# Attention and feed-forward phases of one kernel put in one block, chunks interleaved with the last attention stages, and TensorE fed products of zeros in the first tile

## The chip, the cores and the metric

One core of a Trainium2 chip runs the kernel. The metric is device time in microseconds (us), lower is better. The engines are PE (TensorE; PEld is its weight load), DVE (VectorE), ACT (ScalarE), POOL (GpSimd) and SP (SyncE, which issues the DMAs here). Each has its own in-order program; they wait for each other by semaphores.

## The reference

```python
x = x + xattn(_layernorm(x), ctx, ctx)       # x, ctx: (32, 128, 512) f32; 16 heads, causal mask, softmax
x = x + ffn(_layernorm(x), w_gate, w_up, w_down)

def ffn(x, w_gate, w_up, w_down):            # w_gate, w_up: (2048, 512), w_down: (512, 2048)
    gate = q_act(x) @ q_w(w_gate).T
    up = q_act(x) @ q_w(w_up).T
    inter = silu(gate) * up                  # (.., 2048)
    return q_act(inter) @ q_w(w_down).T
# q_act, q_w: block quantization over 32 values: a power of two from the largest magnitude of the
# block, each value rounded to a tiny float at that scale and clipped
```

## The kernel before

The 4096 rows are 32 tiles of 128 rows (`TILES`). The kernel has two phases, each a block of its own with a barrier between them: `attention_phase` and `ffn_phase`.

**The attention phase** is software-pipelined by `steps` (L144). Every engine hands it a list of (lag, stage); in step s it runs each stage of the list, in the list's order, on tile s - lag. For a tile n, step n + 6 (`SCORE`) has the scores (`scores` L375, `turned_scores` L394, `subtract_maxima` L419, maxima on DVE L712, exponentials on ACT L524), steps n + 7 and n + 8 the products with the values (`weigh` L437, 16 in each half of a tile), step n + 8 (`OUT`) the division by the sums on DVE (L726, L731), the residual add on POOL (`add_attention` L640) and the statistics on DVE (L739). From step n + 12 on the normalised tile `h` is quantized for the second phase: `hidden` on ACT (L532) at lag 12, `round_hidden` on POOL (L647) at 13, `widen` on ACT (L539) at 14, clamp and scale on DVE (L784, L790) at 15, transposes on PE and the copy into `hT` on ACT (L460, L550) at 17. Beside this each even step starts one block of 128 rows of the three weights (16 blocks): loaded, quantized on DVE and POOL, transposed on PE (`turn_weights` L451) and copied by ACT (L561) into `gateT`, `upT`, `downT`. Tile 31 has its scores in step 37; steps 38 to 48 hold only what remains of the last tiles and weight blocks. The transposes of hidden tiles and of weights share one PSUM bank (`turn16`), so that each waits for ACT's copy of the one before it.

**The feed-forward phase** works through 128 chunks (`CHUNKS`): 4 chunks of 512 inner columns for each tile, pipelined by `chunks` (L868) in the same way. For chunk c PE makes the gate and up products (`products` L927, 8 matmuls of 512 columns) in slot c, the transposes of the quantized chunk (`turn_chunk` L935) in slot c + 5 and the down products (`down` L945, 4 matmuls) in slot c + 6. ACT has Silu (L958, slot c + 1), the factor (L964), the widening (L971) and the copy out of the transposes (L978); POOL the rounding to fp8 (L989); DVE in slot c + 1 the product `inter` (L1003), maxima (L1009), exponents (L1023) and inverses (L1038), and in slot c + 4 clamp (L1016) and scale `iq` (L1031); every fourth chunk it adds the residual (L1047) and SP stores the tile (L1061). `products(c)` waits for `inter` of chunk c - 2, since the two PSUM banks of each product alternate.

The tensors of a phase are allocated in that phase; `x1`, `hT` and the three transposed weights span both.

Of the kernel before, what the change touches and what calls it, by code (L numbers as in the profile page):

```python
# [25 lines left out]

# [14 lines left out]
P = 128  # L41
# [63 lines left out]
ABSORB = 2.0 ** 100  # L105

# [6 lines left out]
def build(nc, x, ctx_in, w_gate, w_up, w_down, identity, out):  # L113
# [4 lines left out]
    with ExitStack() as whole:  # L118
        def tensors(stack):
            def sb(name, shape, dt):  # L120
                return stack.enter_context(nc.sbuf_tensor(name, shape, dt))

            def ps(name, shape, dt):
                return stack.enter_context(nc.psum_tensor(name, shape, dt))

            def sem(name):
                return stack.enter_context(nc.semaphore(name))
            return sb, ps, sem

# [9 lines left out]
        attention_phase(nc, tensors, x_rows, ctx_rows, w_gate, w_up, w_down, identity,  # L139
                        x1, hT, gateT, upT, downT, ident, identb)  # L140
        ffn_phase(nc, tensors, out_rows, x1, hT, gateT, upT, downT, identb)
# [23 lines left out]
def attention_phase(nc, tensors, x_rows, ctx_rows, w_gate, w_up, w_down, identity,  # L165
                    x1, hT, gateT, upT, downT, ident, identb):
    with ExitStack() as stack:  # L167
# [9 lines left out]
        minus_half = sb("minus_half", [P, 2], F32)  # L177

# [51 lines left out]

        ident_in = sem("ident_in")
        identb_ready = sem("identb_ready")
        consts_ready = sem("consts_ready")
# [54 lines left out]

        TURN_ORDER = ((0, W_TURN0), (1, W_TURN1), (2, W_TURN2))
# [5 lines left out]
        def turns_until(step):  # L295

            return sum(2 * p + lag + (kind == 1) <= step for p in range(TILES // 2) for kind, lag in TURN_ORDER)

# [7 lines left out]
        def _(sp):  # L306
# [24 lines left out]
            def load_weights(n):  # L331
# [6 lines left out]
                sp.dma_start(wraw[:, 2, :], down_v[i // NK, i % NK]).then_inc(w_in, 16)  # L338
# [6 lines left out]
            steps([(0, load_next_x), (LOAD_CTX, load_next_ctx), (W_LOAD, load_weights)])  # L345

        @block.tensor
        def _(pe):
            pe.wait_ge(identb_ready, 3)
# [8 lines left out]
            def turn_q(n):  # L358
# [5 lines left out]
                mm.then_inc(q_turned, 1)  # L364

            def turn_k(n):
# [6 lines left out]
                mm.then_inc(k_turned, 1)  # L373

# [44 lines left out]
            def subtract_maxima(n):  # L419
# [6 lines left out]
                mm.then_inc(st_done, 1)  # L426

# [27 lines left out]
            def turn_hidden(n):  # L455
# [3 lines left out]
                for k in range(NK):  # L459
# [3 lines left out]

            steps([(SCORE, scores), at(W_TURN2, turn_weights, 2), (TURN_Q, turn_q), at(WEIGH, weigh, 0),
                   at(W_TURN0, turn_weights, 0), (TURN_K, turn_k), (SCORE, turned_scores),
                   (SCORE, mask_turned), (SCORE, turn_maxima), (TURN_H, turn_hidden),
                   (SCORE, subtract_maxima), at(WEIGH, weigh, 1), at(W_TURN1, turn_weights, 1)])

        @block.scalar
        def _(act):  # L470
# [81 lines left out]
            def copy_weights(n, kind):  # L552
# [6 lines left out]
                else:  # L559
                    to = downT[:, i % NK * NK:(i % NK + 1) * NK, i // NK * P:(i // NK + 1) * P]  # L560
                nc.scalar.activation(to, turnw.rearrange("p (k c) -> p k c", k=NK),  # L561
                                     ACT.Copy).then_inc(tw_free, 1)

# [3 lines left out]
                   (TURN_H, copy_hidden), (SCORE, exponentials), at(W_TURN1, copy_weights, 1)])  # L567

        @block.gpsimd
        def _(pool):  # L570
# [101 lines left out]
            def round_weights_back(n, kind):  # L672
                if n % 2:
# [5 lines left out]

            steps([(OUT, add_attention), at(W_BACK2, round_weights_back, 2), (ROUND_H, round_hidden),  # L680
# [4 lines left out]
                   at(W_ROUND, round_weights_back, 1), (INV_ROOT, inverse_root), (MASKS, more_masks)])  # L685

        @block.vector
        def _(dve):
            nc.vector.memset(amax[:, :, :], 0.0).then_inc(edge_ready, 1)
# [159 lines left out]
            def scale_weights(n):  # L849
                if n % 2:  # L850
# [7 lines left out]

            steps([(OUT, reciprocals), (OUT, weigh_outputs), (SHIFT2, shifts2), (SCORE, maxima),
# [5 lines left out]
                   (W_SCALE, scale_weights)])  # L865


def chunks(stages):  # L868

    last = max(lag for lag, _ in stages)
    for step in range(CHUNKS + last):
        for lag, stage in stages:
            if 0 <= step - lag < CHUNKS:
                stage(step - lag)


def ffn_phase(nc, tensors, out_rows, x1, hT, gateT, upT, downT, identb):
    with ExitStack() as stack:  # L880
        sb, ps, sem = tensors(stack)
        sg = sb("sg", [P, 2, D], F32)
        inter = sb("inter", [P, 2, D], F32)
        amax = sb("famax", [P, 2, NB], F32)
        powr = sb("fpowr", [P, 2, NB], I32)
        inv = sb("finv", [P, 2, NB], I32)
        fac = sb("ffac", [P, 3, NB], BF16)
        z8 = sb("fz8", [P, 3, D], FP8)
        zb = sb("fzb", [P, 2, D], BF16)
        iq = sb("iq", [P, IQ, D], BF16)  # L890
        iT = sb("iT", [P, IT, D], BF16)
        y = sb("y", [P, 2, D], F32)

        g_ps = ps("g_ps", [P, 2, D], F32)
        u_ps = ps("u_ps", [P, 2, D], F32)
        t_ps = ps("t_ps", [P, 2, 2 * D], BF16)
        y_ps = ps("y_ps", [P, 2, D], F32)

        gate_ready = sem("gate_ready")
        up_ready = sem("up_ready")  # L900
        silu_ready = sem("silu_ready")
        inter_ready = sem("inter_ready")
        amax_ready = sem("amax_ready")
        powr_ready = sem("powr_ready")
        inv_ready = sem("inv_ready")
        fac_ready = sem("fac_ready")
        z_ready = sem("fz_ready")
        zb_ready = sem("zb_ready")
        clamped = sem("clamped")
        iq_ready = sem("iq_ready")  # L910
        t_ready = sem("t_ready")
        iT_ready = sem("iT_ready")
        down_done = sem("down_done")
        y_free = sem("y_free")
        out_done = [sem(f"out_done{u}") for u in range(2)]

        block = stack.enter_context(nc.Block())

        @block.tensor
        def _(pe):  # L920
            def products(c):
                tile, m, s = c // CH, c % CH, c % 2
                cols = slice(m * D, (m + 1) * D)
                wait(pe, inter_ready, c - 1)
                for w, to, done in ((gateT, g_ps, gate_ready), (upT, u_ps, up_ready)):
                    for k in range(NK):
                        mm = nc.tensor.matmul(to[:, s, :], hT[:, tile, k * P:(k + 1) * P],  # L927
                                              w[:, k, cols], start=(k == 0), stop=(k == NK - 1))
                    mm.then_inc(done, 1)

            def turn_chunk(c):
                pe.wait_ge(iq_ready, c + 1)
                wait(pe, iT_ready, c - 1)
                for k in range(NK):
                    mm = nc.tensor.transpose(t_ps[:, c % 2, k * P:(k + 1) * P],  # L935
                                             iq[:, c % IQ, k * P:(k + 1) * P], identb[:, :])
                mm.then_inc(t_ready, 1)

            def down(c):
                tile, m = c // CH, c % CH  # L940
# [144 lines left out]
```

## Time and profile before

| | us |
|---|---|
| median of 3 runs (lowest, highest) | 762.77 (761.08, 763.21) |
| the profiled execution: its own time | 761.58 |
| its span in the trace | 759.8 |
| mean granted TensorE clock, as a share of full speed | 0.962 |
| busy in the span: PE, DVE, ACT, POOL | 701.1, 633.0, 534.7, 444.6 |
| first gate product of the second phase starts | 389.09 |

The trace's rows give start and duration in us from the span's start. Matmul ends are modelled: of a run of matmuls the distance from one start to the next is what PE takes for it. A row of a stretch gives its length, the busy time of each engine with the number of instructions, the granted TensorE clock (1.00 is 2.4 GHz, 0.50 is 1.2 GHz), the share of the DMA engines and GB/s.

### The profile page before, as it was taken

Reading aid. Unit: us, or ns where it says so; the run is one execution under the profiler, and the core shown is the slowest. Engines: PE = TensorE matmul, PEld = TensorE weight load, DVE = VectorE, ACT = ScalarE, POOL = GpSimd, SP = SyncE. Lnnn points to the kernel's source line nnn. Section 1 sums busy time; section 2 is a strip of 40 time slices with the busy share of each in tenths; the row PEclk is TensorE's granted clock in tenths of the full one; section 3 lists DMA queues with packets and bytes.
Section 4 is the critical chain, followed back from the end, with each engine's and each line's share of the span. In section 5 each row is a group of like instructions: output and inputs, shape, how many; then the busy total and the mean of one; then the engine's idle time right before and its main releaser. Section 6 shows DMA issues by size and latency. Waiting matters only on the chain. (4 is left out here: it accounts for less than half of the span.)

```text
span 759.8 us, 22822 instructions
## 1 busy us (share of the span) xinstructions
PE 701.1 (92%) x8800; PEld 480.3 (63%) x8800; DVE 633.0 (83%) x1426; ACT 534.7 (70%) x887; POOL 444.6 (59%) x451
## 2 busy tenths in 40 slices
PE   3899999999999999997469999999999999999996
PEld 3788888888888888887334444444444444454442
DVE  4388899999999999999558888888888888888886
ACT  4345676767776766775777877787787777777776
POOL 4567788788887888878424434444444444444442
PEclk9799999999999999999569999999999999999999
DMA  5212233323321341210000000000000000000001
GB/s 183 99 47 91 92 100 99 99 73 100 99 73 61 96 121 36 73 58 3 0 1 1 28 29 19 25 29 23 21 30 28 16 28 29 15 29 29 15 28 43
DMA packets 20988, 39.28 MB, mean 52 GB/s; under 512 B 2320, under 2 KB 2448, under 8 KB 20880
## 3 DMA queue, kind: packets, MB, share of 16 engines
q1 hardware_dynamic: 20880, 37.82, 15.1%
q8 instruction: 70, 1.15, 0.6%
q14 instruction: 38, 0.31, 0.1%
HBM read 29.43 MB, written 8.39 MB: 50 GB/s over the span
## 5 line engine op out<-in xcount | busy, mean ns | idle before, releaser
L989 POOL TENSOR_TENSOR fz<-inter,finv 128x512 fp8e4<-128x512 f32 x128 | 151.0, 1180 | 216.9 <-DVE finv L1038 216.9
L971 ACT ACTIVATE fzb<-fz 128x512 bf16<-128x512 fp8e4 x128 | 144.1, 1126 | 0.0
L437 PE MATMUL o_ps<-vals,pT 128*128 128x33 f32 x1024 | 128.0, 281 | 14.1 <-issue 14.1
L437 PEld LDWEIGHTS o_ps<-vals,pT 128*128 128x128 f32 x1024 | 123.3, 197 | 20.4 <-issue 16.6
L1003 DVE TENSOR_TENSOR inter<-sg,u_ps 128x512 f32<-128x512 f32 x128 | 88.0, 688 | 56.9 <-ACT sg L958 49.6
L927 PE MATMUL g_ps<-gateT,hT 128*128 128x512 bf16 x512 | 132.2, 381 | 1.2 <-PEq L167 0.9
L927 PE MATMUL u_ps<-upT,hT 128*128 128x512 bf16 x512 | 132.0, 380 | 0.0
L978 ACT ACTIVATE iT<-t_ps 128x512 bf16<-128x512 bf16 x128 | 76.4, 597 | 78.6 <-PE t_ps L935 78.6
L945 PE MATMUL y_ps<-downT,iT 128*128 128x512 bf16 x512 | 131.2, 379 | 0.0
L1009 DVE TENSOR_REDUCE famax<-inter 128x16 f32<-128x512 f32 x128 | 87.8, 686 | 4.4
L927 PEld LDWEIGHTS g_ps<-gateT,hT 128*128 128x128 bf16 x512 | 49.9, 98 | 62.2 <-issue 2.0
L927 PEld LDWEIGHTS u_ps<-upT,hT 128*128 128x128 bf16 x512 | 50.3, 98 | 61.1 <-issue 1.1
L712 DVE TENSOR_REDUCE tops<-s_ps 128x8 f32<-128x1024 f32 x64 | 75.2, 1217 | 14.9 <-PE s_ps L390 14.9
L524 ACT ACTIVATE pT<-s_ps 128x1024 f32<-128x1024 f32 x64 | 62.0, 1021 | 29.8 <-PE s_ps L424 29.8
L958 ACT ACTIVATE sg<-g_ps 128x512 f32<-128x512 f32 x128 | 74.8, 585 | 3.0 <-PE g_ps L927 3.0
L658 POOL TENSOR_TENSOR wy<-wraw,winv 128x512 f32<-128x512 f32 x48 | 50.8, 1105 | 33.3 <-DVE wfac L817 33.3
L945 PEld LDWEIGHTS y_ps<-downT,iT 128*128 128x128 bf16 x512 | 44.7, 98 | 30.5 <-ACT iT L978 0.3
L935 PEld LDWEIGHTS t_ps<-identb,iq 128*128 128x128 bf16 x512 | 38.7, 98 | 36.2 <-DVE iq L1031 8.2
L1031 DVE TENSOR_TENSOR iq<-fzb,ffac 128x512 bf16<-128x512 bf16 x128 | 56.9, 445 | 0.7 <-issue 0.3
L935 PE MATMUL t_ps<-identb,iq 128*128 128x128 bf16 x512 | 49.6, 219 | 3.9 <-DVE iq L1031 3.8
L640 POOL TENSOR_TENSOR x<-x,attn 128x512 f32<-128x512 f32 x32 | 40.5, 1266 | 8.1 <-DVE attn L731 8.1
L424 PE MATMUL s_ps<-nT,picks 32*128 32x128 f32 x1024 | 37.5, 283 | 6.9 <-ACT nT L518 4.0
(97 smaller groups left out, 1255.4 us busy)
## 6 DMA issues: line engine op xcount, KB each, us to landing
x<-x_dram SPq DMA_DIRECT2D x32, 256.0 KB, 2.7
ctx<-ctx_dram SPq DMA_DIRECT2D x32, 256.0 KB, 2.9
out_dram<-y SPq DMA_DIRECT2D x32, 256.0 KB, 2.0
wraw<-w_gate_dram SPq DMA_DIRECT2D x16, 256.0 KB, 3.5
wraw<-w_up_dram SPq DMA_DIRECT2D x16, 256.0 KB, 3.8
wraw<-w_down_dram SPq DMA_DIRECT2D x16, 256.0 KB, 4.6
ident<-identity_dram SPq DMA_DIRECT2D x1, 64.0 KB, 1.8
```

The costliest lines, as they stand in the source:

```text
L437: mm = nc.tensor.matmul(outputs[:, head // HO, head % HO, :], pT[:, (n * 2 + half) % HALVES, r, g, :], vals[:, u, head, :], start=True, st ...
L524: nc.scalar.activation(pT[:, (n * 2 + half) % HALVES, :, :, :], s_ps[:, half * 2:half * 2 + 2, :, :], ACT.Exp).then_inc(exp_done, 1)
L712: nc.vector.tensor_reduce(tops[:, half * 2:half * 2 + 2, :, 0], s_ps[:, half * 2:half * 2 + 2, :, :], AX, ALU.max, negate=True).then_inc(m ...
L927: mm = nc.tensor.matmul(to[:, s, :], hT[:, tile, k * P:(k + 1) * P], w[:, k, cols], start=(k == 0), stop=(k == NK - 1))
L935: mm = nc.tensor.transpose(t_ps[:, c % 2, k * P:(k + 1) * P], iq[:, c % IQ, k * P:(k + 1) * P], identb[:, :])
L945: mm = nc.tensor.matmul(y_ps[:, tile % 2, :], iT[:, c % IT, k * P:(k + 1) * P], downT[:, m * NK + k, :], start=(m == 0 and k == 0), stop=( ...
L958: nc.scalar.activation(sg[:, s, :], g_ps[:, s, :], ACT.Silu).then_inc(silu_ready, 1)
L971: nc.scalar.activation(blocks_last(zb[:, s, :]), z8[:, c % 3, :].rearrange("p (b j) -> p j b", b=NB), ACT.Copy).then_inc(zb_ready, 1)
L978: nc.scalar.activation(iT[:, c % IT, :], t_ps[:, c % 2, 0:D], ACT.Copy).then_inc(iT_ready, 1)
L989: nc.gpsimd.tensor_tensor(z8[:, c % 3, :].rearrange("p (b j) -> p b j", b=NB), inter[:, s, :].rearrange("p (b j) -> p b j", b=NB), inv[:, ...
L1003: nc.vector.tensor_tensor(inter[:, s, :], sg[:, s, :], u_ps[:, s, :], ALU.mult).then_inc(inter_ready, 1)
L1009: nc.vector.tensor_reduce(amax[:, s, :], inter[:, s, :].rearrange("p (b j) -> p b j", b=NB), AX, ALU.max, apply_absolute_value=True).then_ ...
```

## The change

`steps` now takes a second list, the chunk stages, and both phases are one block without a barrier. The first chunk slot lies at the end of step 37 (`CHUNK_STEP`), behind all of that step's other stages. Steps 37 to 40 get 1, 3, 2 and 4 slots (`FEW`) behind their other stages; from step 41 on each step has 8 slots (`PER_STEP`), and what is due of the attention phase is dealt out over the 8, ahead of the slot's chunk stages. The feed-forward tensors are now views of attention tensors that are done: `sg`, `inter`, `y` in `pT`; `fzb`, `fz8` in `qT`; `iq`, `iT` in `kT`; the small ones in `ctx`; the gate and up products in the banks of `s_ps`, the down products in `o_ps`, the chunk's transposes in the bank `turn` alone up to chunk 74 (`TAIL`), then in `turn` and `turn16` by turns. First uses wait for the last attention reader. Since the last weight blocks are not ready at step 37, the order of the first 8 chunks is changed (`PLACES`) and the blocks of `w_down` are loaded in another order. PE begins with 22 products of zeros (128x128 by 128x512, into a bank that nothing reads then), and issues 3, 4, 3 and 5 more behind `turn_q(0)`, `turn_k(0)`, `turn_q(1)` and `subtract_maxima(0)`.

```diff
+CHUNK_STEP = 37
+CHUNK_LAGS = 7
+FEW = (1, 3, 2, 4)
+PER_STEP = 8
+TAIL = sum(FEW) + (TILES + TURN_H - CHUNK_STEP - len(FEW)) * PER_STEP
+PLACES = ((0, 0), (0, 1), (0, 2), (1, 0), (1, 1), (1, 2), (0, 3), (1, 3))
...
-def steps(stages):
-    last = max(lag for lag, _ in stages)
-    for step in range(TILES + last):
-        for lag, stage in stages:
-            if 0 <= step - lag < TILES:
+def steps(stages, chunk_stages):
+    for step in range(CHUNK_STEP + len(FEW) + ceil((CHUNKS + CHUNK_LAGS - sum(FEW)) / PER_STEP)):
+        due = [(lag, stage) for lag, stage in stages if 0 <= step - lag < TILES]
+        slots = range(slots_until(step - 1), slots_until(step))
+        spread = len(slots) == PER_STEP
+        if not spread:
+            for lag, stage in due:
                 stage(step - lag)
+        for i, chunk in enumerate(slots):
+            if spread:
+                for lag, stage in due[i * len(due) // PER_STEP:(i + 1) * len(due) // PER_STEP]:
+                    stage(step - lag)
+            for lag, stage in chunk_stages:
+                if 0 <= chunk - lag < CHUNKS:
+                    stage(chunk - lag)
...
-                sp.dma_start(wraw[:, 2, :], down_v[i // NK, i % NK]).then_inc(w_in, 16)
+                sp.dma_start(wraw[:, 2, :], down_v[i % NK, i // NK]).then_inc(w_in, 16)
...
+            def fill(count):
+                for _ in range(count):
+                    nc.tensor.matmul(o_ps[:, 0, :], zeros[:, 0:P], zeros, start=True, stop=True)
+            pe.wait_ge(zeros_ready, 1)
+            fill(22)
             pe.wait_ge(identb_ready, 3)
...
                 mm.then_inc(q_turned, 1)
+                if n < 2:
+                    fill(3)
...
                 mm.then_inc(k_turned, 1)
+                if n == 0:
+                    fill(4)
...
                 mm.then_inc(st_done, 1)
+                if n == 0:
+                    fill(5)
...
+            def products(c):
+                (tile, m), s = place(c), c % 2
+                cols = slice(m * D, (m + 1) * D)
+                if c == 0:
+                    pe.wait_ge(exp_done, TILES * 2)
+                if tile == 0:
+                    pe.wait_ge(tw_free, turns_before((m + 1) * NK - 1, 1) + 1)
+                if m == 0:
+                    pe.wait_ge(th_free, tile + 1)
+                wait(pe, inter_ready, c - 1)
...
+            def turn_chunk(c):
+                pe.wait_ge(iq_ready, c + 1)
+                wait(pe, iT_ready, c if t_bank(c - 1) == t_bank(c) else c - 1)
...
+                if c == 0:
+                    act.wait_ge(pv_done, TILES * 2 - 2)
...
+                  [(0, products), (5, turn_chunk), (6, down)])
```

The order of the instructions on PE, from the last scores of tile 31 to where the second phase begins. In the kernel before (L437 is `weigh`, L451 `turn_weights`, L460 `turn_hidden`, L927 `products`):

```order
L424 MATMUL s_ps<-nT,picks 128x128 x16
L437 MATMUL o_ps<-vals,pT 128x33 x16
L451 MATMUL turn<-identb,wM 128x128 x4
L460 MATMUL turn<-identb,hq 128x128 x4
L437 MATMUL o_ps<-vals,pT 128x33 x8
L451 MATMUL turn<-identb,wM 128x128 x8
L460 MATMUL turn<-identb,hq 128x128 x4
L451 MATMUL turn<-identb,hT 128x128 x4
L460 MATMUL turn<-identb,hq 128x128 x4
L451 MATMUL turn<-identb,hT 128x128 x8
L460 MATMUL turn<-identb,hq 128x128 x32
L167 UNCONDITIONAL_BRANCH
```

All products stand behind the last of the 11 groups of transposes of hidden tiles. In the changed kernel, PE from the same place on (L534 is `weigh`, L548 `turn_weights`, L557 `turn_hidden`, L573 `products`, L585 `turn_chunk` whose chunk lies in `kT`; steps 38 and 39 end with the rows x4 of L573):

```order
L534 MATMUL o_ps<-vals,pT 128x33 x8
L573 MATMUL s_ps<-gateT,hT 128x512 x4
L573 MATMUL s_ps<-upT,hT 128x512 x4
L534 MATMUL o_ps<-vals,pT 128x33 x8
L548 MATMUL turn<-identb,wM 128x128 x4
L557 MATMUL turn<-identb,hq 128x128 x4
L534 MATMUL o_ps<-vals,pT 128x33 x8
L548 MATMUL turn<-identb,wM 128x128 x4
...
L573 MATMUL s_ps<-upT,hT 128x512 x4
L585 MATMUL turn<-identb,kT 128x128 x4
L548 MATMUL turn<-identb,hT 128x128 x4
L557 MATMUL turn<-identb,hq 128x128 x4
```

Products of chunk 0 now stand between the two halves of `weigh` of different tiles, and ten chunks' products stand ahead of step 41. On POOL, before (L640 is `add_attention`, L647 `round_hidden`):

```order
L640 TENSOR_TENSOR x<-x,attn 128x512
L677 TENSOR_TENSOR hT<-hT,wy 128x512
L647 TENSOR_TENSOR z<-h,inv 128x512
L632 TENSOR_SCALAR spread<-mv 128x2
L635 TENSOR_TENSOR rstd<-spread,minus_half 128x2
L640 TENSOR_TENSOR x<-x,attn 128x512
L647 TENSOR_TENSOR z<-h,inv 128x512 x2
```

and in the changed kernel (L811 `add_attention`, L818 `round_hidden`, L855 the rounding of a chunk, whose `fz8` is shown as `qT`):

```order
L811 TENSOR_TENSOR x<-x,attn 128x512
L848 TENSOR_TENSOR hT<-hT,wy 128x512
L818 TENSOR_TENSOR z<-h,inv 128x512
L803 TENSOR_SCALAR spread<-mv 128x2
L806 TENSOR_TENSOR rstd<-spread,minus_half 128x2
L855 TENSOR_TENSOR qT<-pT,ctx 128x512 x3
L811 TENSOR_TENSOR x<-x,attn 128x512
L818 TENSOR_TENSOR z<-h,inv 128x512
L855 TENSOR_TENSOR qT<-pT,ctx 128x512 x2
```

The residual add of tile 31 now stands behind the rounding of chunks 0, 1 and 2. ACT's program holds two table loads in both kernels, the second ahead of the first Silu.

## Rows read from the trace of the kernel before

**Rows 1.** The page, part 1: busy time, share and instructions of each engine.

```profile
PE 701.1 (92%) x8800; PEld 480.3 (63%) x8800; DVE 633.0 (83%) x1426; ACT 534.7 (70%) x887; POOL 444.6 (59%) x451
```

**Rows 2.** Stretches: length, PE, PEld, DVE, ACT, POOL busy; clock, DMA share, GB/s.

```profile
200.00:300.00 100.00, 92.45 (x1910) 83.38 (x1902) 96.53 (x183) 69.16 (x105) 83.07 (x86) 0.97 0.28 87
...
600.00:700.00 100.00, 100.00 (x570) 49.59 (x569) 82.70 (x224) 78.69 (x143) 42.62 (x36) 1.00 0.06 23
...
26.00:28.00 2.00, 2.00 (x14) 1.88 (x10) 1.76 (x2) 0.72 (x2) 0.00 (x0) 0.50 0.00 0
...
355.70:361.45 5.75, 3.85 (x26) 3.64 (x26) 4.28 (x12) 1.43 (x2) 5.58 (x6) 0.68 0.00 0
...
364.70:370.20 5.50, 1.61 (x13) 0.86 (x10) 4.07 (x12) 4.10 (x6) 3.04 (x3) 0.50 0.00 0
370.20:372.00 1.80, 0.87 (x7) 0.64 (x8) 1.77 (x7) 1.01 (x2) 1.63 (x3) 0.50 0.00 0
```

**Rows 3.** Timeline of PE, tiles 0 to 3: start, duration, instruction, [idle before <-releaser].

```profile
8.94 1.09 PE L362 MATMUL turn<-ident,qn 128*128 128x128 f32 x4 [8.94 <-ACT qn L492]
...
10.81 1.09 PE L371 MATMUL turn<-ident,ctx 128*128 128x128 f32 x4 [0.78 <-ACT qT L498]
...
13.52 2.05 PE L390 MATMUL s_ps<-kT,qT 32*128 32x128 f32 x32
...
24.07 2.12 PE L390 MATMUL s_ps<-kT,qT 32*128 32x128 f32 x32
...
38.19 1.16 PE L390 MATMUL s_ps<-kT,qT 32*128 32x128 f32 x32
39.28 0.66 PE L362 MATMUL turn<-ident,qn 128*128 128x128 f32 x4
39.77 1.87 PE L437 MATMUL o_ps<-vals,pT 128*128 128x33 f32 x16
...
47.88 0.38 PE L390 MATMUL s_ps<-kT,qT 32*128 32x128 f32 x4
```

**Rows 4.** Timeline between the two phases, and chunk 10's first product.

```profile
352.12 1.94 ACT L524 ACTIVATE pT<-s_ps 128x1024 f32<-128x1024 f32 x2 [0.75 <-PE s_ps L424]
...
356.82 2.74 PE L437 MATMUL o_ps<-vals,pT 128*128 128x33 f32 x16 [2.87 <-issue]
...
389.05 1.28 ACT L958 ACT_TABLE_LOAD   x1 [0.27 <-PEq L167]
...
412.68 1.03 PE L927 MATMUL g_ps<-gateT,hT 128*128 128x512 bf16 x4
```

**Rows 5.** Timeline of one slot of the second phase, all engines.

```profile
602.55 1.03 PE L927 MATMUL g_ps<-gateT,hT 128*128 128x512 bf16 x4
...
603.15 0.43 DVE L1031 TENSOR_TENSOR iq<-fzb,ffac 128x512 bf16<-128x512 bf16 x1
...
603.29 1.19 POOL L989 TENSOR_TENSOR fz<-inter,finv 128x512 fp8e4<-128x512 f32 x1 [1.62 <-DVE finv L1038]
...
604.13 0.69 DVE L1003 TENSOR_TENSOR inter<-sg,u_ps 128x512 f32<-128x512 f32 x1 [0.56 <-ACT sg L958]
604.27 0.39 PE L935 MATMUL t_ps<-identb,iq 128*128 128x128 bf16 x4
...
604.70 0.60 ACT L978 ACTIVATE iT<-t_ps 128x512 bf16<-128x512 bf16 x1 [0.60 <-PE t_ps L935]
...
605.19 1.13 ACT L971 ACTIVATE fzb<-fz 128x512 bf16<-128x512 fp8e4 x1
...
605.36 1.03 PE L927 MATMUL g_ps<-gateT,hT 128*128 128x512 bf16 x4
```

**Rows 6.** Timeline of DVE, two products of chunks a full slot apart.

```profile
397.78 0.69 DVE L1003 TENSOR_TENSOR inter<-sg,u_ps 128x512 f32<-128x512 f32 x1
...
399.93 0.68 DVE L1003 TENSOR_TENSOR inter<-sg,u_ps 128x512 f32<-128x512 f32 x1
```

**Rows 7.** The instructions of L1031: duration ns min/median/max, first and last start.

```profile
L1031 DVE TENSOR_TENSOR iq<-fzb,ffac x128: 420/426/1274, 399.6 to 753.9; 128x512 bf16<-128x512 bf16 x128
```

More of the change, by code:

```diff
@@ L25 @@
 from contextlib import ExitStack
+from math import ceil
 import numpy as np
@@ L137, in build, with slots_until, place @@
         identb = sb("identb", [P, P], BF16)
[L139 to L151 removed]
+        layers(nc, tensors, x_rows, ctx_rows, out_rows, w_gate, w_up, w_down, identity,
+               x1, hT, gateT, upT, downT, ident, identb)
+def slots_until(step):
+    late = step - CHUNK_STEP + 1
+    if late <= len(FEW):
+        return sum(FEW[:max(late, 0)])
+    return sum(FEW) + (late - len(FEW)) * PER_STEP
+def place(c):
+    return PLACES[c] if c < len(PLACES) else (c // CH, c % CH)
+def steps(stages, chunk_stages):
[5 more added lines that the diff above has]
+            for lag, stage in due:
+                stage(step - lag)
+        for i, chunk in enumerate(slots):
[5 more added lines that the diff above has]
+                    stage(chunk - lag)
 def at(lag, stage, *which):
@@ L287, in attention_phase @@
         wq_ready = sem("wq_ready")
+        gate_ready = sem("gate_ready")
+        up_ready = sem("up_ready")
+        silu_ready = sem("silu_ready")
+        inter_ready = sem("inter_ready")
+        famax_ready = sem("famax_ready")
+        fpowr_ready = sem("fpowr_ready")
+        finv_ready = sem("finv_ready")
+        ffac_ready = sem("ffac_ready")
+        fz_ready = sem("fz_ready")
+        fzb_ready = sem("fzb_ready")
+        fzb_clamped = sem("fzb_clamped")
+        iq_ready = sem("iq_ready")
+        t_ready = sem("t_ready")
+        iT_ready = sem("iT_ready")
+        down_done = sem("down_done")
+        y_free = sem("y_free")
+        out_done = [sem(f"out_done{u}") for u in range(2)]
         TURN_ORDER = ((0, W_TURN0), (1, W_TURN1), (2, W_TURN2))
@@ L344, in _, with store @@
             load_ctx(1)
-            steps([(0, load_next_x), (LOAD_CTX, load_next_ctx), (W_LOAD, load_weights)])
+            def store(c):
+                tile, m = place(c)
+                u = tile % 2
+                if m != CH - 1:
+                    return
+                sp.wait_ge(y_free, tile + 1)
+                sp.dma_start(out_rows[tile * P:(tile + 1) * P, :], y[:, u, :]
+                             ).then_inc(out_done[u], 16)
+            steps([(0, load_next_x), (LOAD_CTX, load_next_ctx), (W_LOAD, load_weights)],
+                  [(0, store)])
+            for u in range(2):
+                sp.wait_ge(out_done[u], 16 * TILES // 2)
         @block.tensor
         def _(pe):
+            def fill(count):
[3 more added lines that the diff above has]
+            fill(22)
             pe.wait_ge(identb_ready, 3)
@@ L857, in scale_weights, with multiply @@
                                         ).then_inc(wq_ready, 1)
+            def multiply(c):
+                s = c % 2
+                dve.wait_ge(silu_ready, c + 1)
+                dve.wait_ge(up_ready, c + 1)
+                if c == 0:
+                    dve.wait_ge(pv_done, TILES * 2 - 1)
+                wait(dve, fz_ready, c - 1)
+                nc.vector.tensor_tensor(inter[:, s, :], sg[:, s, :], u_ps[:, s, :], ALU.mult
+                                        ).then_inc(inter_ready, 1)
@@ new lines, in inverses, with add_up @@
+            def inverses(c):
+                s = c % 2
+                dve.wait_ge(fpowr_ready, c + 1)
+                nc.vector.tensor_scalar(finv[:, s, :], fpowr[:, s, :], -1.0, INV_BITS, ALU.mult,
+                                        ALU.add).then_inc(finv_ready, 1)
+            def add_up(c):
+                tile, m = place(c)
+                u = tile % 2
+                if m != CH - 1:
+                    return
+                dve.wait_ge(down_done, c + 1)
+                wait(dve, out_done[u], tile // 2 * 16)
+                nc.vector.tensor_tensor(y[:, u, :], y_ps[:, u, :], x1[:, tile, :], ALU.add
+                                        ).then_inc(y_free, 1)
```

292 lines of the change are left out of this document (116 added, 176 removed).

## The prediction

> **What bounds the kernel now.** I read the page's busy times first, then the stretches, then the timeline at three places. PE is busy for 701.1 of 759.8 us and DVE for 633.0 [rows 1], but such means join three regimes. In the attention phase PE and DVE are both over 92% busy [rows 2]. In the second phase PE alone is full: 100.00 of 100, with DVE at 82.70, ACT at 78.69 and POOL at 42.62 [rows 2]. One slot there is 605.36 - 602.55 = 2.81 us, from one gate product to the next; DVE idles 0.56 and ACT 0.60 in it [rows 5]. 128 slots make 360 us, which the change leaves as they are. Between the two regimes lies the third, the tail of the attention phase: the last exponentials end at 352.12 + 1.94 = 354.06, and the second phase begins at 389.05 with a table load [rows 4]. In these 35 us PE does little (3.85 of 5.75, 1.61 of 5.50, 0.87 of 1.80) at a granted clock of 0.68 and then 0.50 [rows 2]. The fourth place is the start: PE does nothing until 8.94 [rows 3].
>
> **The start.** Before, the four transposes at 8.94 and those at 10.81 take 1.09, and the scores at 13.52 take 2.05; the same work takes 0.66 and 1.16 at 39.28 and 38.19 [rows 3]. If the products of zeros have brought the clock to 2.4 GHz by 8.9, the path to the first maxima is shorter by 0.43 + 0.43 + 0.89, and about 0.25 for the masks ahead of the scores: 2.0. The clock then fell again: 0.50 at 26 to 28 [rows 2], after an idle stretch behind the first `subtract_maxima`. From tile 1's scores to tile 2's it is 38.19 - 24.07 = 14.1 us, and to tile 3's from there 9.7; one `weigh` half at full clock is 1.87 [rows 3]. I take a step at full clock as 10.4, between 9.7 and the first one's 10.55, so 3.7 more. Together **-5.8**. The cost of the feeding: a 512-column product takes 0.215 at full clock (four in 0.86) and twice that at half, so 22 take between 4.7 and 9.5 us; begun near 1 us (DVE has only to fill 128x512 zeros first) they end by 8.9 if the clock rises after some of them. If it never rose they would end at 10.6 and delay the path by 1.6. The later groups of 3 to 5 take 0.65 to 1.1; the gap behind `turn_q(0)` is 0.78 [rows 3]. I cost them at nothing; what hides them are the waits for ACT's copies, and if a copy is not the later one, it is 0.1 each. Bounds: 1.6 lost to 6.4 gained. The attention steps after this are what they were, so the gain is passed on whole.
>
> **The handover.** I follow the changed order by the old trace's clock times, without the 5.8.
> - Chunk 0's products (1.73, two groups of four) start at 354.1 and fill the idle 2.87 ahead of `weigh` at 356.82 [rows 4]. With PE fed there the clock should hold, and two halves of `weigh` are 1.87 each rather than 2.74 and more. Between them stand three groups of transposes with ACT's copies (0.60) and one widening (1.13) [rows 5], each waiting for the one before in the shared bank: the up-weight copy ends near 362.8.
> - Only now ACT loads the Silu table (1.28) and makes the first Silu (0.6): DVE's first `inter` is at 364.8, 3.4 us after its own work of step 38 ended (4.28 busy in 355.70 to 361.45 [rows 2]). PE has chunk 1 behind it and waits 1.5 us.
> - DVE: three slots without clamp and scale, 2.15 [rows 6] less 0.4 each, end at 370.1. Then step 39's stages, 5.5 us of DVE [rows 2]. The POOL add of tile 31 now stands behind the rounding of chunk 2 (1.19 [rows 5]), and DVE's statistics behind the add: 0.6 more, so 376.2. Then `inter` of chunk 3 (0.7), for which chunk 5's products wait: PE idles some 5 us, from 371.9 to 376.9.
> - Step 40: behind chunk 5's products (1.73) come the first `turn_chunk`, its copy 0.60, a widening 1.13, a factor 0.2, `hidden` 0.8, then weight, hidden and weight transposes, each behind a copy of 0.60 and one widening. Chunk 6 is tile 0's last quarter (`PLACES`), and waits for the last up-weight copy: 385.2. Four slots of 2.81 later chunk 10 starts: 396.4. Before it was 412.68 [rows 4], so 16.3 earlier.
> - That is at full clock. An idle of 2.87 there was followed by a clock of 0.50 for 30 us [rows 2, 4]; one of 5 will likely do the same. At 1.2 GHz products 5 and 6 cost 1.7 more each and the rest of the stretch 1.4: chunk 10 at 401.2, 11.5 earlier. I take 399.5, nearer to the half clock: 13.2.
>
> **Steps 41 to 48.** PE has 9 more groups of four transposes, 0.22 each (604.27 to the next product [rows 5]), on the path since PE is full: +2.0. ACT gets 0.8 + 1.13 + 0.6 in eight slots that have 8 x 0.60 idle, DVE 1.8 to 3.5 against 8 x 0.56, POOL one rounding against 8 x 1.62 [rows 2, 5]: nothing, hidden under PE's 2.81. A stage that makes ACT late by 1.13 stays harmless as `down` needs a copy that ended 1.8 us earlier; without that cover it would cost its own length. The same margin covers the single transposes bank: the copy at 604.70 ends at 605.3, the next transposes are at 607.1. The end of the kernel and the DMAs (w_down's blocks in another order, the same sizes) do not change.
>
> Handover and steps: -13.2 + 2.0 = **-11.2**. Bounds: 9.5 (half clock through) to 29. The latter is PE without any idle: ten products 17.3, five `turn_chunk` 1.1, four `down` 3.5, attention's remains 5.5 (two halves of `weigh`, eight groups of transposes), from 354.1 to 381.5, so 31.2 less 2.0.
>
> **The sum**, against the profiled execution's 761.58: 761.6 - 5.8 - 11.2 = **744.6**. The median of the runs shown is 762.8, 1.2 above it; I leave that as part of the range.
>
> **The Trainium skill** has a rule against mixing the phases. The scale `iq` takes 0.42 at best and 1.27 at worst [rows 7]; normally it starts at 603.15, just ahead of POOL's rounding at 603.29 [rows 5]. SBUF — State Buffer, section "SBUF: two separate sides", says that VectorE (two SBUF inputs or a 2-port mode) and GpSimd share a port pair by an exclusive lock, which the first to start holds for the whole instruction. By that rule, the trace agrees. Applied to every slot, it would make the third rival below; I take that the order inside a slot is unchanged, so it strikes only once or twice in eight slots.
>
> **The rivals.**
> - *A short handover*: DVE is not 5 us late at chunk 3 and ACT's chain at step 40 overlaps more than I let it; the clock then holds. For it: durations in the timeline overlap by 0.1 at each change of instruction. Against: three engines in order wait for each other in a ring. It gives 18 to 29 with steps' cost paid, so 727 to 738, say 735. Chance 0.22.
> - *The fed clock does not hold*: it falls in tile 1 as before, since the gaps ahead of the exponentials remain; only 2.0 or less of the 5.8 comes, or the handover has another wait of a few us. 748 to 757, say 750. For it: PE still idles for the two halves of the exponentials. Chance 0.21.
> - *Slower: POOL ahead of DVE.* If the dealt stages shift the two so that POOL's rounding starts first, `iq` and the clamp each wait for it: 2.15 + 0.85 + 0.85 = 3.85 per slot against PE's 2.81. It is slower from 17 / 1.04 = 16 slots on; over the 64 slots of steps 41 to 48 it gives 744.6 + 67 = 811, and with `iq` alone (3.0, 0.19 each) 757. Against: DVE starts each slot's `iq` right behind the inverses on which POOL waits. Chance 0.04.
> - *No change*: the tail's chains, not the barrier, hold the chunks back until step 41, and the start gains nothing: within 2.3 of 762. Chance 0.02.
> - The forecast, 739 to 748: 0.51.
>
> **How the numbers follow.** The range 735 to 753 takes in the forecast, the middle of the short handover and most of the second rival. A measurement can tell 0.3%, 2.3 us, from no change. Faster: 0.51 + 0.22 + 0.21 = 0.94; same 0.02; slower 0.04.
>
> **What would show it.** At the start: four transposes near 8.9 in 0.66, a clock of 1.00 throughout 20 to 36, tile 2's scores near 32.4 instead of 38.19. At the handover: chunk 0's products within 0.2 of the last exponentials; PE idle ahead of chunk 5's products, ended by `inter`; chunk 10 at about 393.7 on the new span (399.5 less 5.8); a clock of 0.50 for some us there. Later: slots of 2.81 with PE at 100%, `iq` mostly 0.43. Wrong: if slots of steps 41 to 48 are over 2.9, if PE's wait there is for a copy of ACT or for `iq`, or if the first transposes start after 9.2.

## The result and the profile after

The changed kernel takes 753.99 us (median of 4 runs, 753.07 to 754.38) against 762.99 us of the kernel before measured with it: ratio 0.9879, 95% interval 0.9847 to 0.9912. It is 9.0 us faster where 17 were forecast, and lies 1 us outside the range of 735 to 753. The profiled execution took 754.38 us, with this span and busy time on the page:

```profile
span 752.3 us, 22927 instructions
...
PE 707.8 (94%) x8837; PEld 475.8 (63%) x8837; DVE 641.3 (85%) x1427; ACT 533.7 (71%) x887; POOL 445.7 (59%) x451
```

**The start** answers to [rows 3]; columns as there:

```profile
1.17 7.83 PE L436 MATMUL o_ps<-hT 128*128 128x512 bf16 x22 [1.17 <-DVE hT L870]
8.83 0.60 PE L453 MATMUL turn<-ident,qn 128*128 128x128 f32 x4
...
12.31 1.13 PE L485 MATMUL s_ps<-kT,qT 32*128 32x128 f32 x32
...
21.83 1.16 PE L485 MATMUL s_ps<-kT,qT 32*128 32x128 f32 x32
...
31.52 1.16 PE L485 MATMUL s_ps<-kT,qT 32*128 32x128 f32 x32
```

The 22 products last until the first transposes start at 8.83; these take 0.60 instead of 1.09. The scores of tile 1 take 1.16 instead of 2.12. The steps of tiles 0 and 1 are 9.5 and 9.7 us instead of 10.55 and 14.1.

**The handover** answers to [rows 4]:

```profile
346.20 1.94 ACT L665 ACTIVATE pT<-s_ps 128x1024 f32<-128x1024 f32 x2 [0.75 <-PE s_ps L519]
...
348.20 1.04 PE L573 MATMUL s_ps<-gateT,hT 128*128 128x512 bf16 x4 [0.16 <-ACT pT L665]
...
359.60 0.69 DVE L1048 TENSOR_TENSOR pT<-pT,s_ps 128x512 f32<-128x512 f32 x1 [4.06 <-ACT pT L711]
...
371.34 1.04 PE L573 MATMUL s_ps<-gateT,hT 128*128 128x512 bf16 x4 [3.38 <-DVE pT L1048]
...
377.53 0.59 PE L557 MATMUL turn<-identb,hq 128*128 128x128 bf16 x4 [2.65 <-ACT gateT L702]
...
394.34 1.03 PE L573 MATMUL s_ps<-gateT,hT 128*128 128x512 bf16 x4
```

Chunk 0 starts at 348.20, 0.06 behind the last exponentials; chunk 5 waits 3.38 us for `inter` of chunk 3 (the wait in brackets names L1048, which is `inter`); the transposes at 377.53 wait 2.65 us for a copy of ACT; chunk 10 starts at 394.34, where the forecast had about 393.7. The stretches (length, PE, PEld, DVE, ACT, POOL busy, clock) answer to [rows 2]:

```profile
20.00:30.00 10.00, 8.99 (x196) 7.56 (x195) 4.75 (x7) 4.94 (x8) 5.72 (x9) 1.00 0.26 79
...
350.00:360.00 10.00, 8.40 (x53) 6.04 (x52) 4.49 (x12) 5.01 (x7) 5.41 (x6) 0.76 0.00 0
360.00:370.00 10.00, 7.17 (x34) 2.92 (x32) 8.26 (x24) 6.91 (x13) 5.39 (x5) 0.90 0.01 2
370.00:380.00 10.00, 4.71 (x24) 2.44 (x24) 6.34 (x19) 4.75 (x8) 4.23 (x5) 0.62 0.00 1
380.00:390.00 10.00, 9.69 (x38) 4.25 (x39) 4.38 (x12) 4.89 (x10) 2.37 (x2) 0.70 0.00 0
```

**The sum by stretches.** I cut each trace at four marks: the start of tile 31's first scores (L390, L485), of the gate products of chunks 10 and 74, and the span's end. In us:

| stretch | before | after | difference | forecast |
|---|---|---|---|---|
| to tile 31's scores | 344.72 | 338.80 | -5.9 | -5.8 |
| to chunk 10 | 67.96 | 55.54 | -12.4 | -13.2 |
| chunks 10 to 74 | 181.00 | 191.19 | +10.2 | +2.0 |
| chunk 74 to the end | 166.12 | 166.77 | +0.6 | 0 |
| span | 759.8 | 752.3 | -7.5 | -17.0 |

To tile 31's scores and to chunk 10 the sums are near the forecast. What is missing lies in the 64 slots over which the last attention stages are dealt. I call slot n the time from chunk n's gate products to those of chunk n + 1. The trace shows two kinds of long slots there. One is single, in step 43: slots 27 and 28 take 10.2 us (6.02 and 4.17) where 5.6 were forecast:

```profile
447.38 1.03 PE L599 MATMUL o_ps<-downT,kT 128*128 128x512 bf16 x4
...
449.18 0.81 ACT L673 ACTIVATE h<-x,shift,rstd 128x512 f32<-128x512 f32 x1
...
450.02 0.69 DVE L942 TENSOR_REDUCE amax<-h 128x16 f32<-128x512 f32 x1 [2.96 <-ACT h L673]
450.62 0.68 DVE L1048 TENSOR_TENSOR pT<-pT,s_ps 128x512 f32<-128x512 f32 x1
...
451.45 1.86 PE L573 MATMUL s_ps<-gateT,hT 128*128 128x512 bf16 x4 [3.05 <-DVE pT L1048]
```

DVE stands for 2.96 us at the maxima of hidden tile 31, for which ACT has not yet made `h`; behind them in its program is the chunk's `inter`, and for that PE waits. In this trace the clock has then fallen: four products take 1.7 us instead of 0.86. The other kind is slots 23, 31, 37 and 45, with 3.35 to 3.45 us, the four in which ACT's widening of a hidden tile is dealt; here ahead of chunk 24:

```profile
434.03 1.13 ACT L680 ACTIVATE zb<-z 128x512 bf16<-128x512 fp8e4 x1
435.06 0.59 ACT L711 ACTIVATE pT<-s_ps 128x512 f32<-128x512 f32 x1
...
435.69 0.69 DVE L1048 TENSOR_TENSOR pT<-pT,s_ps 128x512 f32<-128x512 f32 x1 [0.63 <-ACT pT L711]
...
436.52 1.02 PE L573 MATMUL s_ps<-gateT,hT 128*128 128x512 bf16 x4 [0.47 <-DVE pT L1048]
```

ACT's widening of a hidden tile stands ahead of Silu; Silu, `inter` and PE's next products follow one upon the other, 0.47 us late. The trace gives this order; that it is the cause, and what each is worth, the experiments show.

### The profile page after: what moved, and what is told of

Read it like the earlier page. It is cut to its first block, busy times and chain, and to the rows that moved or that the text cites. A ratio compares the mean times of both kernels' runs of the same rounds, so it can differ in the third digit from the quotient of the medians.

```text
span 752.3 us, 22927 instructions
## 1 busy us (share of the span) xinstructions
PE 707.8 (94%) x8837; PEld 475.8 (63%) x8837; DVE 641.3 (85%) x1427; ACT 533.7 (71%) x887; POOL 445.7 (59%) x451
## 4 chain that ended last, share of the span: by engine, by line
PE 59%; DVE 17%; issue 13%; ACT 10%; POOL 0%; DVEq 0%; ACTq 0%; POOLq 0%
PE s_ps L573 14%; PE o_ps L534 13%; DVE pT L1048 7%; PE o_ps L599 6%; PE s_ps L445 5%; PE s_ps L519 4%; PE s_ps L499 4%; PE s_ps L485 4%; ACT pT L711 3%; ACT qT L724 3%; DVE ctx L1054 2%; PE turn L453 2%; PE turn L585 2%; DVE tops L894 2%; PE turn L464 2%
## 5 line engine op out<-in xcount | busy, mean ns | idle before, releaser
L855 POOL TENSOR_TENSOR qT<-pT,ctx 128x512 fp8e4<-128x512 f32 x128 | 151.3, 1182 | 227.9 <-DVE ctx L1083 223.7
L724 ACT ACTIVATE qT<-qT 128x512 bf16<-128x512 fp8e4 x128 | 144.2, 1126 | 0.0
L573 PE MATMUL s_ps<-gateT,hT 128*128 128x512 bf16 x512 | 134.9, 387 | 9.9 <-DVE pT L1048 8.8
L731 ACT ACTIVATE kT<-turn 128x512 bf16<-128x512 bf16 x128 | 76.5, 598 | 85.3 <-PE turn L585 85.2
L534 PE MATMUL o_ps<-vals,pT 128*128 128x33 f32 x1024 | 124.7, 277 | 12.1 <-issue 12.1
L573 PE MATMUL s_ps<-upT,hT 128*128 128x512 bf16 x512 | 134.5, 386 | 0.0
L599 PE MATMUL o_ps<-downT,kT 128*128 128x512 bf16 x512 | 132.1, 381 | 0.1
L534 PEld LDWEIGHTS o_ps<-vals,pT 128*128 128x128 f32 x1024 | 119.7, 192 | 19.3 <-issue 15.5
L1048 DVE TENSOR_TENSOR pT<-pT,s_ps 128x512 f32<-128x512 f32 x128 | 87.8, 686 | 50.7 <-ACT pT L711 50.1
L573 PEld LDWEIGHTS s_ps<-gateT,hT 128*128 128x128 bf16 x512 | 49.1, 99 | 72.8 <-issue 10.6
L1054 DVE TENSOR_REDUCE ctx<-pT 128x16 f32<-128x512 f32 x128 | 87.8, 686 | 4.4
L573 PEld LDWEIGHTS s_ps<-upT,hT 128*128 128x128 bf16 x512 | 50.9, 99 | 62.9 <-issue 4.4
L711 ACT ACTIVATE pT<-s_ps 128x512 f32<-128x512 f32 x128 | 75.3, 589 | 0.8 <-PE s_ps L573 0.8
L585 PEld LDWEIGHTS turn<-identb,kT 128*128 128x128 bf16 x512 | 39.2, 99 | 36.7 <-DVE kT L1076 8.6
L1076 DVE TENSOR_TENSOR kT<-qT,ctx 128x512 bf16<-128x512 bf16 x128 | 55.9, 437 | 0.5 <-ACT ctx L717 0.3
L585 PE MATMUL turn<-identb,kT 128*128 128x128 bf16 x512 | 50.0, 221 | 4.0 <-DVE kT L1076 3.8
L811 POOL TENSOR_TENSOR x<-x,attn 128x512 f32<-128x512 f32 x32 | 40.6, 1268 | 0.8 <-DVE attn L913 0.8
```

The costliest lines, as they stand in the source:

```text
L534: mm = nc.tensor.matmul(outputs[:, head // HO, head % HO, :], pT[:, (n * 2 + half) % HALVES, r, g, :], vals[:, u, head, :], start=True, st ...
L585: mm = nc.tensor.transpose(t_ps[t_bank(c)][:, k * P:(k + 1) * P], iq[:, c % IQ, k * P:(k + 1) * P], identb[:, :])
L724: nc.scalar.activation(blocks_last(fzb[:, s, :]), fz8[:, c % 3, :].rearrange("p (b j) -> p j b", b=NB), ACT.Copy).then_inc(fzb_ready, 1)
L731: nc.scalar.activation(iT[:, c % IT, :], t_ps[t_bank(c)][:, 0:D], ACT.Copy).then_inc(iT_ready, 1)
L855: nc.gpsimd.tensor_tensor(fz8[:, c % 3, :].rearrange("p (b j) -> p b j", b=NB), inter[:, s, :].rearrange("p (b j) -> p b j", b=NB), finv[: ...
L1048: nc.vector.tensor_tensor(inter[:, s, :], sg[:, s, :], u_ps[:, s, :], ALU.mult).then_inc(inter_ready, 1)
```

## The experiments

All ratios are to the kernel before, measured beside each. The dealt steps are steps 41 to 48 with their 64 slots. e1 to e4 ran on one chip beside a kernel before of 763.56, e5 to e8 on a second beside 761.38, e9 and e10 on a third beside 762.71; between these groups ratios and stretches of traces compare, not medians.

**e1: the products of zeros alone**, in the kernel before. The edit takes over the `fill` calls and the zeros that they need (a view of `hT`, set to 0 by DVE), and nothing else:

```diff
+            pe.wait_ge(zeros_ready, 1)
+            fill(22)
             pe.wait_ge(identb_ready, 3)
...
+                    fill(3)
...
+                    fill(4)
...
+                    fill(5)
```

> The kernel before, in two blocks, with the products of zeros alone. Theory: the start is worth 6.0 us by itself (tile 31's last exponentials end at 348.1 in the changed kernel's trace against 354.06), so 0.8% faster than the kernel before, about 757, granted clock 1.00 through tiles 1 and 2, and the tail as before. Rival: the start's gain is eaten in the attention phase without the merge: under 2 us.

Measured: 754.77 us, 0.9889 (0.9867 to 0.9911); in its trace tile 31's scores are at 338.09 and the span is 754.1. By the trace the start alone is worth 5.7 us of span, by the medians 8.8. The 3.1 between them is which execution was traced: that of e1 took 755.93, 1.2 above e1's median, and that of the kernel before 761.58, 2.0 below the median beside e1. The tail did not stay quite as before: from tile 31's scores to chunk 10 it is 69.8 us against 68.0.

**e2: the merge alone**, all `fill` calls out.

> The changed kernel without any product of zeros. Theory: the merge alone is worth 1.5 to 3 us (7.5 of the span less 6.0), so about 760, with tile 2's scores back at 38.2. Rival: the parts are not additive, and the merge alone gives 7 us or nothing.

Measured: 756.5 us, 0.9922 (0.9894 to 0.995), trace span 754.6, tile 31's scores at 342.21. The merge alone gives 7.1 us by the medians: the rival's number, and the theory's 760 missed by 3.5. The two halves sum to 15.9 us of medians against 9.0 for both. A part of it the traces explain: without `fill` the clock in tile 1 does not fall the same way each time. e2's trace:

```profile
20.00:30.00 10.00, 7.80 (x141) 7.06 (x144) 4.97 (x10) 4.63 (x7) 4.40 (x7) 0.83 0.16 54
30.00:40.00 10.00, 9.63 (x221) 8.75 (x221) 5.54 (x9) 4.74 (x7) 8.00 (x7) 1.00 0.42 134
```

Here it is 0.83 and then 1.00, where the kernel before had 0.66 and 0.82, and tile 31's scores came 2.5 us sooner. From tile 31's scores to the end, where `fill` plays no part, it is 415.1 before, 416.0 in e1, 413.5 in the changed kernel and 412.4 in e2: the merge is worth 1.6 to 3.6 us by the traces. Of the 1.1 us by which e2 is shorter here than the changed kernel, one slot tells: slot 27 takes 6.02 in both, but slot 28 takes 2.81 in e2, where the clock did not fall behind the wait, and 4.17 in the changed kernel. What else stands between the traces and the medians is open.

**e3: the hidden maxima one place later on DVE**, in the dealt steps only:

```diff
         spread = len(slots) == PER_STEP
+        if spread and len(due) > 1 and due[0][1].__name__ == "hidden_maxima":
+            due[0], due[1] = due[1], due[0]
```

> The changed kernel, with the hidden maxima dealt one place later on DVE in the steps of 8 slots, behind the clamp. Theory: in step 43 DVE stands for 2.96 us at the maxima of tile 31, since ACT's hidden stage is dealt to slot 2 and the maxima to slot 1; with it go PE's wait of 3.05 and the half clock behind it, 4.6 us together: about 749.5, no slot over 3.6 us between chunks 10 and 74. Rival: the wait only moves to the next crossing of the two lists, and under 1 us is won.

Measured: 749.99 us, 0.9814 (0.9789 to 0.984). Chunks 10 to 74 take 186.73 us instead of 191.19, 4.5 less, and slots 27 and 28 are 2.8 and 3.0. The theory holds: ACT's list and DVE's have different lengths (3 and 5 stages in step 43), so that the same dealing rule puts ACT's `hidden` into slot 2 of the step (counted from 0) and DVE's maxima of it into slot 1; the edit moves them to slot 3. Of the 4.5 us, 3.2 are slot 27, the wait. The 1.2 of slot 28 depend on the execution: behind the same 6.02 us of slot 27 that slot took 2.81 in the traces of e2 and e8, both kernels with the crossing.

**e4: as e3, and DVE's dealt stages behind the chunk's maxima.** `steps` gets an argument `after`, the place among the chunk stages at which the dealt ones stand (0 in the changed kernel, 2 for DVE here):

```diff
-            for lag, stage in chunk_stages:
+            for k, (lag, stage) in enumerate(chunk_stages):
+                if spread and k == after:
+                    for late, other in due[i * len(due) // PER_STEP:(i + 1) * len(due) // PER_STEP]:
+                        other(step - late)
```

> As e3, and what is dealt out on DVE stands behind the chunk's maxima instead of ahead of its product, where POOL is idle. Theory of the port: the hidden tiles' scale and clamp (1.27 and 1.14 us in steps 41 to 48) fall to 0.43 and 0.28, and slots of those steps to 2.81 to 2.9: another 2 to 3 us, about 747. Rival, DVE has simply too much in a slot: durations fall but slots stay near 3.0, under 1 us. Rival, POOL's rounding is late instead since the inverses come later: no gain.

Measured: 748.95 us, 0.9811 (0.9786 to 0.9837); against e3's 0.9814 no difference that can be told. The hidden tiles' scale and clamp on DVE, between 394 and 496 us (busy, mean ns), in the changed kernel and then in e4:

```profile
L972 DVE TENSOR_TENSOR hq<-zb,fac 128x512 bf16<-128x512 bf16 x4 | 5.1, 1270 | 0.0
L966 DVE TENSOR_SCALAR zb<-zb 128x512 bf16<-128x512 bf16 x4 | 4.6, 1140 | 0.0
```

```profile
L974 DVE TENSOR_TENSOR hq<-zb,fac 128x512 bf16<-128x512 bf16 x4 | 1.7, 416 | 0.0
L968 DVE TENSOR_SCALAR zb<-zb 128x512 bf16<-128x512 bf16 x4 | 1.1, 284 | 0.0
```

The durations fell as the theory of the port said, by 0.85 each, but chunks 10 to 74 took only 0.85 us less (185.88). The 2 to 3 us expected of it were wrong, and the rival's "under 1 us" came: where DVE's dealt stages stand is not what makes most slots long, as 23, 31, 37 and 45 stay at 3.34 to 3.45.

**e5: as e3, and ACT's dealt stages behind Silu** (`after=1` for ACT, DVE as in e3).

> As e3, and what is dealt out on ACT stands behind the slot's Silu instead of ahead of it. Theory: PE's next gate product waits for inter, which ends only 0.54 us ahead of it in a full slot, and a hidden widening of 1.13 us ahead of Silu makes it 0.5 to 0.6 late; behind Silu it falls into ACT's idle 0.60 ahead of the copy. Slots 23, 31, 37 and 45 fall from 3.4 to about 2.9, and chunks 10 to 74 take some 2 us less than in e3 (186.7): about 747.5. Rival: DVE's own extra work makes inter late, and nothing changes.

Measured: 746.76 us, 0.9807 (0.9784 to 0.983). Chunks 10 to 74 take 182.70 us, 4.0 less than in e3, twice what I expected; slots 23, 31, 37 and 45 are under 2.95. By ratio e5 cannot be told from e3 (0.9807 against 0.9814, beside different runs of the kernel before), so that the 4.0 us rest on the slots of the traces; those of e6, e7, e9 and e10, which have this edit too, show 182.2 for the same chunks.

**e6: both behind**, and **e10: the same again**.

> e4 and e5 together: dealt stages behind Silu on ACT and behind the chunk's maxima on DVE. Theory: chunks 10 to 74 take 183.5 to 184.5 us (181.0 before, 2.0 for nine groups of transposes), against 185.9 in e4: about 747. Rival: the copy of the transposes, now behind the dealt stage, comes late for the down products, and slots get longer again.

> The kernel of e6 once more beside e9, to set their difference on one chip: 743 to 744 if the first timing holds, handover 55.7 against the last scores.

Measured: e6 743.72 us, 0.978 (0.975 to 0.981); e10 744.74 us, 0.9758 (0.9728 to 0.9788). Both together against the changed kernel, 0.978 and 0.9758 against 0.9879, lie outside each other's intervals. Chunks 10 to 74 take 182.22 and 182.21 us, 0.8 us under the forecast's 183.0. In e6 the same moment as above:

```profile
430.01 0.59 ACT L713 ACTIVATE pT<-s_ps 128x512 f32<-128x512 f32 x1
430.48 1.15 ACT L682 ACTIVATE zb<-z 128x512 bf16<-128x512 fp8e4 x1
430.93 0.68 DVE L1050 TENSOR_TENSOR pT<-pT,s_ps 128x512 f32<-128x512 f32 x1
431.52 0.60 ACT L733 ACTIVATE kT<-turn 128x512 bf16<-128x512 bf16 x1
431.86 1.03 PE L575 MATMUL s_ps<-gateT,hT 128*128 128x512 bf16 x4
```

Silu now comes ahead of the widening, `inter` ends 0.25 us before PE wants it, and PE starts on time, 2.81 us behind the chunk before.

**e7: e6 with products into idle time of the handover**: 16 ahead of chunk 5's, on live data, into the transposes' bank, whose content nothing reads then.

```diff
+                if c == 5:
+                    pe.wait_ge(n_copied, TILES)
+                    for _ in range(16):
+                        nc.tensor.matmul(turn[:, :], hT[:, 0, 0:P], hT[:, 0, :], start=True, stop=True)
```

> As e6, with 16 products of 512 columns on live data into the idle transposes bank ahead of chunk 5's products, where PE waits 3.4 us for inter. Theory of the clock: it stays at 1.00 through 360 to 390, chunk 5's and 6's products take 1.73 each instead of 2.5 and 3.4, and chunk 10 starts 3 to 4 us earlier against the last scores (55.5 us behind them): about 743.5. Rival: the handover hangs on DVE's and ACT's chains and not on PE's speed; under 1.5 us.

Measured: 742.84 us, 0.975 (0.9726 to 0.9774). From tile 31's scores to chunk 10 it is 54.93 us against 55.71 in e6: 0.8 less, so the rival's number. But the clock had not stayed up either:

```profile
350.00:360.00 10.00, 8.83 (x50) 7.03 (x52) 3.53 (x11) 4.78 (x7) 4.65 (x6) 0.67 0.00 0
...
370.00:380.00 10.00, 4.84 (x31) 2.33 (x30) 6.75 (x20) 5.49 (x9) 4.33 (x5) 0.86 0.00 1
```

So it does not tell the two apart; e9 does.

**e8: only the first 22 products of zeros**, the groups of 3, 4, 3 and 5 out of the changed kernel.

> The changed kernel with only the first 22 products of zeros, without the groups of 3, 4, 3 and 5. Theory: the first transposes still take 0.6, but the clock falls in tile 1 and tile 2's scores come 2 to 4 us later than at 31.5: 756 to 758. Rival: the first group alone holds it, and the time is the changed kernel's, 754.

Measured: 755.76 us, 0.9925 (0.9897 to 0.9954). Tile 31's scores are at 342.67, 3.9 us later than in the changed kernel, and the clock fell behind tile 0:

```profile
20.00:30.00 10.00, 8.64 (x96) 7.93 (x100) 4.75 (x7) 4.01 (x6) 5.20 (x9) 0.54 0.17 55
```

By the traces the small groups are worth more than the 22: they hold what the first gained. The 22 alone show no gain against e2, which has no product of zeros: 0.9925 against 0.9922, and tile 31's scores at 342.67 against 342.21, since e2's clock happened to fall for less long in tile 1 (0.83 in 20 to 30). e8's runs spread over 7.1 us.

**e9: e7 with more of them**, so that PE has little idle time between 348 and 390; `warm(count, sem, value)` waits for the semaphore and then issues `count` of e7's products:

```diff
+                if c == 0:
+                    warm(4, n_copied, TILES)
...
+                if n == 28 and kind in (0, 2):
+                    warm(3, n_copied, TILES)
+                if n == 30 and kind == 0:
+                    warm(10, iT_ready, 1)
```

> As e7, with more products into the idle transposes bank: 4 behind chunk 0's, 3 behind each of the first two weight transposes of steps 38 and 39, 10 behind those of step 40, so that PE has hardly an idle us from 348 to 390. Theory of the clock: it stays at 1.00 through 350 to 390 (e7: 0.67, 0.99, 0.86, 0.79) and chunk 10 starts 2 to 3 us earlier against the last scores than e7's 54.9: about 740.5. Rival: the chains of ACT and DVE set the handover, and it is 54 to 55 again, 742 to 743.

Measured: 741.28 us, 0.9711 (0.9681 to 0.9741), beside e10's 0.9758. From tile 31's scores to chunk 10 it is 52.35 us against 55.93 in e10 and 54.93 in e7.

```profile
350.00:360.00 10.00, 8.19 (x62) 5.61 (x61) 5.24 (x14) 5.07 (x7) 5.61 (x6) 1.00 0.00 0
360.00:370.00 10.00, 9.77 (x51) 4.31 (x49) 8.34 (x24) 6.85 (x12) 5.38 (x5) 1.00 0.01 2
370.00:380.00 10.00, 7.16 (x40) 3.27 (x40) 6.90 (x20) 5.50 (x9) 4.33 (x5) 0.94 0.00 1
380.00:390.00 10.00, 10.00 (x51) 4.80 (x50) 5.50 (x17) 6.53 (x12) 3.07 (x3) 0.89 0.01 2
```

The clock is held to 370 and falls once more for a short time at chunk 6 (0.94 and 0.89), and the handover is 3.6 us shorter than in e10, which has none of these products. Every run of e9 (738.68 to 743.57) is under every run of e10 (743.84 to 745.38). This is the fastest of the kernels, some 21 us under the kernel before by the medians and, by the ratios, some 13 under the changed one.

## Why the prediction was right and wrong

- **The start, -5.8: the mechanism right, the size in part by luck.** It is -5.9 at tile 31's scores. The first products end at 8.8, and the later groups hold the clock in tile 1; e8 shows these to be worth 3.9, where I had 3.7. But at tile 2's scores the gain was 6.7 (31.52 against 38.19; I had 32.4), and 0.75 was lost again on the way to tile 31, where I took the steps as unchanged. What I did not price is that the fall of the clock in tile 1 differs by execution: without the small groups tile 2's scores come at 38.19 in the kernel before, at 35.88 in e8 and at 35.04 in e2. Against e2's trace the gain at tile 31 is 3.4, not 5.9.
- **The handover, -13.2: right in its steps and nearly in size**, -12.4. Chunk 0 starts right behind the exponentials, DVE waits for the Silu table and the weight copy (4.06 us, I had 3.4), chunk 5 waits for `inter` (3.38, I had 5), and step 40's chain of copies holds chunk 6. One detail missed: with PE fed by chunk 0 the clock was to hold through `weigh`; it was 0.76 in 350 to 360. e9 shows what holding the clock up gives in the handover, 3.6 us; the prediction had put 4.8 between full and half.
- **Steps 41 to 48: the step that failed.** I summed each engine's extra work over eight slots against its idle time over eight slots and wrote "nothing, hidden under PE's 2.81" for all but PE's own 2.0 us. Measured were +10.2 us where the forecast had +2.0. The sum per eight slots holds: with the stages placed otherwise, e6 takes 182.2 us for these chunks. (That it lies under 183.0 comes from the kernel before, where slots 20 and 47 take 3.23 and 3.33, as `iq` takes 1.27 and 1.12 us in them beside a rounding of POOL; neither e6 nor e10 has such a slot there.) What failed is the cover within one slot. I named the copy for `down` (1.8 us of margin) as what a late ACT runs into; the margin that counts is that of `inter`, which [rows 5] hold: it starts at 604.13, lasts 0.69 and so ends 0.54 us ahead of the gate products at 605.36. A stage of 1.13 us ahead of Silu spends that and PE waits for the rest. So the term put at nothing was 4.0 us by e5, and 4.5 by e3 for the crossing that the next point names. The forecast's own sign of being wrong, slots over 2.9 in these steps, came; the wait was for `inter`, which it did not name.
- **The lists of two engines cross**, which I did not look for. The order of the instructions on ACT and DVE would have shown that DVE's maxima of tile 31 are dealt a slot ahead of ACT's `hidden` of it. e3 gives it as 4.5 us, 3.2 in the slot with the wait and 1.2 in the next at half clock, which other executions did not have.
- **The port.** I allowed one or two slow instructions in eight slots. The hidden tiles' scale took 1.27 us where it starts 0.2 us behind a rounding of POOL, and 0.416 away from it. The Trainium skill's page SBUF — State Buffer, section "SBUF: two separate sides", says that VectorE and GpSimd share a port pair which the first to start holds for its whole instruction. By that rule, the trace agrees. The chunks' own `iq` stayed at 0.44 on average, so the slower rival did not come. e4 prices the place of DVE's stages, the port with it, at 0.85 us.
- **The rivals.** The time fell within the second one's 748 to 757, but not for its reasons: the clock in tile 1 held, and the handover was 0.8 off. None of the rivals had the slots of steps 41 to 48 long by `inter`. The kernel in which the dealt stages are really hidden, e6, takes 743.7 and, as e10, 744.7 us, where the forecast was 744.6.
- **Behind chunk 74**, +0.6 where I had 0. It is slot 74, 3.50 us against 3.24 in the kernel before, and slot 101, 3.24 against 2.81. In slot 74 of the changed kernel, PE's transposes wait for `iq` (L1076), which starts 0.21 us behind POOL's rounding since ACT's factor came late:

```profile
586.54 1.05 POOL L855 TENSOR_TENSOR qT<-pT,ctx 128x512 fp8e4<-128x512 f32 x1 [2.11 <-ACT qT L724]
586.75 1.12 DVE L1076 TENSOR_TENSOR kT<-qT,ctx 128x512 bf16<-128x512 bf16 x1 [0.29 <-ACT ctx L717]
...
587.93 0.40 PE L585 MATMUL turn<-identb,kT 128*128 128x128 bf16 x4 [0.51 <-DVE kT L1076]
```

The third rival's mechanism did occur, in slots 74 and 101, as it did in slots 20, 47 and 74 of the kernel before.

- **Left over**: the medians of e1 and e2 sum to more than the traces explain.

## What to carry to other kernels

When stages are dealt between the slots of a full engine, adding up idle time per engine says only whether they fit; where in the slot each stands decides whether they are free. Look for the shortest margin on the ring of waits, here Silu, `inter` and the next products with 0.54 us, and put the extra work behind that link, not ahead of it. Deal dependent stages of two engines by one table of slots, not by a rule on the length of each engine's own list. Idle time of PE that lies outside the full stretches may be filled with products that nobody reads, if the bank is free: here it was worth 3.4 to 5.9 us at the start, by which trace without it one takes, and 3.6 in the handover.

## What the runs showed of the hardware

- Products of zeros bring and hold the granted clock at 1.00: 22 of them from 1.17 to 8.8 us, and groups of 3 to 5 in waits of under 1.3 us. The 3.05 us wait of slot 27 was followed by a clock of 0.50 in the changed kernel and by 1.00 in e2 and e8, so that a wait of that length does not always bring a fall. Without the small groups it fell to 0.54 in 20 to 30 us (e8).
- In the handover of the changed kernel the clock fell near 355 us (0.76 in 350 to 360), when PE had waited for no longer than 0.82 and 0.78 us in the 8 us before (chunk 0's products to `weigh`, and for a copy). I had expected it to fall only after a wait like the 2.87 us of the kernel before. In e9, with products in those waits, it was 1.00 from 350 to 370.
- The same 128x512 scale takes 1.27 us on DVE when it starts 0.2 us behind a rounding of POOL, 0.42 when POOL is idle, and the clamp 1.14 and 0.28: place in the slot changed them three- and fourfold, and chunks 10 to 74 by 0.85 us.
